# A decoder block at 128 query and 256 key positions: reordered work in the crossing and tail steps of its two attentions

### What is the reference?

```python
def block(x, ctx):                       # both (8, 128, 512), float32
    # 32 query heads, 8 key/value heads, head size 128
    x = layernorm(x + attn_causal_bias(x, w_qkv) @ w_o)
    kv = concat([ctx, x], axis=1)        # 256 keys for each sequence
    q, k, v = rms_norm(x @ Wq), rms_norm(kv @ Wk), kv @ Wv
    x = layernorm(x + softmax(q @ k.T / sqrt(128)) @ v @ Wo)
    up = lambda w, a, b: x @ tile(w, (1, 4)).T + 0.5 * x @ a.T @ b.T
    h = silu(up(w1q, a1, b1)) * up(w3q, a3, b3)      # 1376 wide
    y = h @ tile(w2q, (1, 4)).T + 0.5 * h @ a2.T @ b2.T
    return layernorm(x + y)
```

### What does the change do?

Six things are reordered or moved; no operation is added or removed.

- In the tail steps and in step 60 of the first attention, the output projection multiplies all high outputs first (8 products) and waits for the low outputs only before the last 4.
- VectorE splits the two halves of the up weights (`split_wg`) inside step 60, ahead of `inverse_sums`, and inside step 61; before, each stood at the end of steps 59 and 60.
- The residual additions of steps 2 and 3 of the first attention, and the query weight splits beside them, move into the following step, behind `low_outputs`.
- The eight context halves are loaded and split in seven steps (one, two, one, and then one in each of four steps), where they took two each in four steps.
- In `second`, VectorE's `low_probs` stands ahead of `turn_blocks_k` in every step; before, in steps 1 and 2 only.
- GpSimd takes `sum_chunks` of a later sequence after the first of its three `sum_quarters` and not after all of them.

```diff
--- before.py
+++ after.py
@@ -59,7 +59,8 @@
 LATE_PV = (2, JOIN)
 FIRST_KEYS = 4
 LATE_SUM = range(STEPS - 5, STEPS + 3)
-CONTEXT = {6: 0, 7: 1, STEPS - 8: 2, STEPS - 7: 3}
+EARLY_SUM = (3, 4)
+CONTEXT = {5: (0,), 6: (1, 2), 7: (3,), STEPS - 8: (4,), STEPS - 7: (5,), STEPS - 6: (6,), STEPS - 5: (7,)}
 O_ORDER = (2, 3, 0, 1)
 X2_LATE = 5
 
@@ -448,9 +449,8 @@
                     load_q(g + 2, b - 4)
                 if b == 3 and not last:
                     load_kv(g + 1)
-                if s + 1 in CONTEXT:
-                    load_context(2 * CONTEXT[s + 1])
-                    load_context(2 * CONTEXT[s + 1] + 1)
+                for j in CONTEXT.get(s + 1, ()):
+                    load_context(j)
                 crossing(second, g, b)
                 if b >= 4:
                     load_o(g + 1, O_ORDER[b - 4])
@@ -660,13 +660,24 @@
                         mm = pe.matmul(ps[:, B_O, :], l, r, start=j == 0 and i == 0, stop=j == a and i == 2)
                 mm.then_inc(pv_done[a], 1)
 
-            def project_out(a, g, b):
+            def project_out(a, g, b, high_first=False):
                 s = B * g + b
                 if a == 0 and peeled(g) and s == 2:
                     pe.wait_ge(dve_q[0], 6)
                 par = b % 2
+                need(pe, dve_y[a], s - 2)
+                if high_first:
+                    pe.wait_ge(act_o[a], s - 1)
+                    for n, h in enumerate(O_ORDER):
+                        tok = slice(h * S, (h + 1) * S)
+                        for i, w in enumerate((woH, woL)):
+                            pe.matmul(ps[:, B_Y, :], OH[:, par, tok], w[:, h], start=n == 0 and i == 0, stop=False)
+                    pe.wait_ge(dve_o[a], s - 1)
+                    for n, h in enumerate(O_ORDER):
+                        mm = pe.matmul(ps[:, B_Y, :], OL[:, par, h * S:(h + 1) * S], woH[:, h], start=False, stop=n == HPG - 1)
+                    mm.then_inc(o_done[a], 1)
+                    return
                 pe.wait_ge(dve_o[a], s - 1)
-                need(pe, dve_y[a], s - 2)
                 for n, h in enumerate(O_ORDER):
                     if b == 2:
                         pe.wait_ge(dve_wo if h < 2 else pool_wo, 2 * (g + G * a) + h % 2 + 1)
@@ -786,7 +797,7 @@
                     turn_norm(NORM_TURN[0][s])
                 crossing(second, g, b)
                 if live(g, b, -2):
-                    project_out(0, g, b)
+                    project_out(0, g, b, peeled(g) and s == JOIN - 1)
 
             def second(g, b):
                 s = B * g + b
@@ -821,7 +832,7 @@
                     up(0, 1)
                 if s == TAIL:
                     keep_warm(6, B_T)
-                project_out(1, g, b)
+                project_out(1, g, b, True)
                 if s <= STEPS:
                     lora_in(s - TAIL)
                 else:
@@ -1053,8 +1064,8 @@
                 if wo_step(g, b, 1) and live(g, b, 0):
                     split_wo(0, g)
                 if peeled(g) and s in CONTEXT:
-                    c = CONTEXT[s]
-                    for n in range(2):
+                    for j in CONTEXT[s]:
+                        c, n = j // 2, j % 2
                         act.wait_ge(in_c[n], 16 * (c + 1))
                         high(cH[:, c, n * HALF:(n + 1) * HALF], rawc[:, n]).then_inc(act_c, 1)
 
@@ -1384,6 +1395,9 @@
                     residual(0, (s - 1) // B, (s - 1) % B)
                 if live(g, b, -2) and not (peeled(g) and s == JOIN):
                     low_outputs(0, s - 2, b - 2)
+                if peeled(g) and s in EARLY_SUM:
+                    residual(0, g, b - 1)
+                    split_wq(g + 1, wq_block(g, b - 1))
                 if first_turn(g, b):
                     low_keys(g, b)
                 if wo_step(g, b, 2) and live(g, b, 0):
@@ -1415,9 +1429,10 @@
                 if live(g, b, -1) and not (peeled(g) and s in (STEPS, JOIN - 1)):
                     low_probs(0, s - 1)
                 crossing(second, g, b)
-                if live(g, b, -2) and not (peeled(g) and s + 1 >= LATE_SUM.start):
+                early = peeled(g) and s + 1 in EARLY_SUM
+                if live(g, b, -2) and not early and not (peeled(g) and s + 1 >= LATE_SUM.start):
                     residual(0, g, b)
-                if 0 <= wq_block(g, b) < 2 and refills(0, g):
+                if 0 <= wq_block(g, b) < 2 and refills(0, g) and not early:
                     split_wq(g + 1, wq_block(g, b))
 
             def maximum(g, b):
@@ -1454,6 +1469,8 @@
                     low_queries_keys(g, b)
                 if live(g, b, 2):
                     query_sums(g, b)
+                if peeled(g) and s == TAIL - 1:
+                    split_wg(0)
                 if peeled(g) and s == 2:
                     split_wo(w)
                 if live(g, b, 0):
@@ -1478,20 +1495,16 @@
                     turn_blocks_q(g, b)
                 if b == 4 and refills(1, g):
                     split_wkv(w + 1)
-                if peeled(g) and s in (1, 2):
+                if live(g, b, -1):
                     low_probs(1, s - 1)
                 if live(g, b, 3):
                     turn_blocks_k(g, b)
-                if live(g, b, -1) and not (peeled(g) and s in (1, 2)):
-                    low_probs(1, s - 1)
                 if peeled(g) and s in NORM_TURN[1]:
                     take_norm(NORM_TURN[1][s])
                 if live(g, b, -2):
                     residual(1, g, b)
                 if peeled(g) and STEPS - B <= s - 2 < TAIL - 3 and live(g, b, -2):
                     norm_stats(1, s - 2 - (STEPS - B))
-                if peeled(g) and TAIL - 2 <= s < TAIL:
-                    split_wg(s - TAIL + 2)
 
             def tail(g, b):
                 s = B * g + b
@@ -1513,6 +1526,7 @@
                     query_sums(g, b)
                 if s == TAIL:
                     norm_stats(1, 2)
+                    split_wg(1)
                 if s >= STEPS - 1 and s <= STEPS:
                     split_b13(s - STEPS + 1)
                 if s < STEPS:
@@ -1657,9 +1671,9 @@
                 if wq_block(g, b) in (2, 3) and refills(0, g):
                     split_wq(g + 1, wq_block(g, b))
                 if peeled(g) and s in CONTEXT:
-                    c = CONTEXT[s]
-                    for n in range(2):
-                        pool.wait_ge(act_c, 2 * c + n + 1)
+                    for j in CONTEXT[s]:
+                        c, n = j // 2, j % 2
+                        pool.wait_ge(act_c, j + 1)
                         cols = slice(n * HALF, (n + 1) * HALF)
                         low(cL[:, c, cols], rawc[:, n], cH[:, c, cols]).then_inc(pool_c, 1)
                 crossing(second, g, b)
@@ -1739,12 +1753,13 @@
             for b in range(1, B):
                 if b == 1:
                     norm_apply(1, 7)
-                for q in range(1, 4):
+                sum_quarters(b, 1)
+                if b < 3:
+                    sum_chunks(b + 5)
+                for q in (2, 3):
                     sum_quarters(b, q)
                 if b >= 2:
                     last_norm(b - 2)
-                if b < 3:
-                    sum_chunks(b + 5)
             for b in range(B - 2, B):
                 last_norm(b)
 
```

### What did one profiled run look like?

The page is one execution under the profiler, slowest core; times in us unless marked ns, Lnnn a source line. Parts: engine busy times, 40 slices in busy tenths (PEclk is TensorE's granted clock), DMA queues, the critical chain, the costliest instruction groups (busy, mean ns, idle before and its releaser), DMA issues.

```text
span 1374.0 us, 25912 instructions
## 1 busy us (share of the span) xinstructions
PE 1356.9 (99%) x7804; PEld 1192.5 (87%) x7804; DVE 1061.6 (77%) x1954; ACT 849.9 (62%) x2886; POOL 596.9 (43%) x945
## 2 busy tenths in 40 slices
PE   9999999999999999999999999999999999999998
PEld 8888888888888888888888888888888888887887
DVE  6777787878787879788677776776877877778888
ACT  6555564545454555677676676776666767666543
POOL 2232231313131325674454543554545545456865
PEclk9999999999999999999999999999999999999999
DMA  7353434343444353576676667665676667666101
GB/s 256 107 163 107 132 107 130 107 130 107 130 109 130 108 159 100 142 223 192 190 206 187 189 193 205 200 194 166 199 203 200 189 192 205 189 195 211 46 16 47
DMA packets 162951, 214.94 MB, mean 156 GB/s; under 512 B 18352, under 2 KB 115376, under 8 KB 162480
## 3 DMA queue, kind: packets, MB, share of 16 engines
q1 hardware_dynamic: 162864, 214.02, 54.5%
HBM read 133.73 MB, written 80.22 MB: 156 GB/s over the span
## 4 chain that ended last, share of the span: by engine, by line
PE 87%; DVE 6%; POOL 2%; issue 2%; ACT 2%; DMA 1%; SPq 0%; POOLq 0%; DVEq 0%; ACTq 0%
PE ps L675 23%; PE ps L600 18%; PE ps L549 12%; PE ps L578 11%; PE ps L660 9%; PE ps L634 6%; PE ps L627 3%; PE ps L727 1%; PE ps L629 1%; DVE junk L1239 1%; DVE PL L1175 1%; POOL pr L1601 1%; DMA turned_p<-pT 1%; ACT pr L941 0%; PE ps L757 0%
## 5 line engine op out<-in xcount | busy, mean ns | idle before, releaser
L1599 POOL TENSOR_TENSOR pr<-pr,rsum 128x128 f32<-128x128 f32 (+1 forms) x128 | 65.6, 512 | 660.8 <-DVE rsum L1284 660.8
L941 ACT ACTIVATE pr<-ps,nbias,qsc 128x256 f32<-128x256 f32 x256 | 141.3, 562 | 106.3 <-DVE nbias L1432 105.7
L675 PE MATMUL ps<-woH,OH 128*128 128x512 f32 x512 | 201.6, 394 | 3.6 <-DVE OL L1175 3.5
L675 PE MATMUL ps<-woL,OH 128*128 128x512 f32 x512 | 200.0, 391 | 0.0
L675 PE MATMUL ps<-woH,OL 128*128 128x512 f32 x512 | 199.4, 389 | 0.0
L1601 POOL TENSOR_SCALAR pr<-pr,rsum 128x128 f32<-128x128 f32 (+1 forms) x384 | 172.9, 468 | 0.0
L859 ACT ACTIVATE OH<-ps 128x512 fp32r<-128x512 f32 x128 | 76.8, 600 | 149.5 <-PE ps L660 149.5
L600 PE MATMUL ps<-wkH,xH 128*128 128x256 f32 x512 | 145.5, 284 | 0.0
L600 PE MATMUL ps<-wkH,xL 128*128 128x256 f32 x512 | 144.9, 283 | 0.0
L600 PE MATMUL ps<-wkL,xH 128*128 128x256 f32 x512 | 144.8, 283 | 0.0
L1028 ACT ACTIVATE pr<-sc_b,nmax 128x128 f32<-128x128 f32 x256 | 99.8, 391 | 61.6 <-DVE nmax L1375 61.6
(11 more groups left out here) (179 smaller groups left out, 4194.4 us busy)
## 6 DMA issues: line engine op xcount, KB each, us to landing
turned_p<-pT SPq DMA_DIRECT2D x244, 128.0 KB, 2.4
PT<-turned_p SPq DMA_DIRECT2D x61, 512.0 KB, 3.7
turned_qk<-qkT SPq DMA_DIRECT2D x256, 96.0 KB, 2.1
QKt<-turned_qk SPq DMA_DIRECT2D x64, 384.0 KB, 3.8
turned_p<-pT SPq DMA_DIRECT2D x256, 80.0 KB, 1.9
PT<-turned_p SPq DMA_DIRECT2D x64, 320.0 KB, 2.9
rawq<-in_wq SPq DMA_DIRECT2D x64, 256.0 KB, 3.4
rawko<-in_wo SPq DMA_DIRECT2D x64, 256.0 KB, 4.1
```

Source lines behind the costliest of these rows:

```text
L675: mm = pe.matmul(ps[:, B_Y, :], l, r, start=n == 0 and i == 0, stop=n == HPG - 1 and i == 2)
L941: x = act.activation(pr[:, h, :].rearrange("p (j k r) -> p k j r", j=2, k=4), keys, ACT.Exp, bias=nbias[:, h:h + 1], scale=qsc[:, b % 2, h ...
```

### How fast was the old version?

| what | value |
|---|---|
| median of 3 runs | 1377.14 us (1377.12 to 1377.61) |
| the profiled execution, its own time | 1375.96 us |
| its span in the profile | 1374.0 us |
| TensorE (PE) busy | 1356.9 us, 99% of the span |
| VectorE (DVE) busy | 1061.6 us, 77% |
| ScalarE (ACT) busy | 849.9 us, 62% |
| GpSimd (POOL) busy | 596.9 us, 43% |
| chain of work that ended last, PE's share | 87% (DVE 6%, POOL 2%) |

### What was expected?

TensorE was taken to bound the kernel, busy 1356.9 of 1374.0 us, so only its waits could be won. The terms 2.6 + 0.5 + 1.4 - 1.0 + 0.6 = 4.1 us gave 1373.0 us, range 1370.0 to 1376.0.

### Did it help?

The kernel needs nearly the same time, 0.32% less.

| what | before | after |
|---|---|---|
| median of 7 runs | 1377.12 us (1375.96 to 1379.14) | 1372.32 us (1371.44 to 1374.40) |
| ratio of the times | | 0.9968 (95%: 0.9956 to 0.9980), 4.4 us less (2.8 to 6.1) |
| the profiled execution, its own time | 1375.96 us | 1373.69 us |
| its span | 1374.0 us | 1371.8 us |

The two profiled executions are 2.3 us apart where the medians are 4.8 us apart: the one before is the fastest of its seven, the one after is the second slowest of its seven. So a total of the traces may not be set against a total of the times; stages have to be compared. The ratio of the times and its interval are taken over all runs and not from the medians, so 4.4 us is the figure for the gain.

A forecast was written before the change was run, and what follows sets the result against it.

The forecast's parts named there:

- The waits are a ceiling, and the steady steps hold nothing to win: TensorE's waits for low outputs, low probabilities and chunk sums, together 7.4 us, cap the gain; nothing to win in steady steps.
- Low outputs, 2.6 us in the tail and 0.5 us in the crossing: Output projection: high products cover late low parts, moved up weights take most of step 60's wait; 2.6 plus 0.5 us.
- Low probabilities, 1.4 us in the first attention: Ahead of weighted values: residuals, weight splits and context halves no longer standing ahead give 1.4 of 2.7 us.
- GpSimd becomes the limit and gives back 1.0 us: First sequence's last two quarter sums: GpSimd, idling only 1.23 and 0.29 us, limits; 1.0 us of tail gain given back.
- Chunk sums, 0.6 us: Ahead of the late transposes: GpSimd's later idle time can hold a chunk sum; 0.6 of 1.2 us of waits won.
- The way to the other side: Low probabilities before key transposes delay keys' DMA: 0.1 us in each of 60 cross-attention steps, 6 us lost, 1379 us; slower 0.06.

The follow-up runs named there:

- the tail's parts alone: Against the kernel before: only high outputs first in the tail's output projection, up weights split inside steps 60 and 61, and the earlier chunk sum; 1374.66 us, ratio 0.9985.

### Why was the prediction right, and which of its terms were not?

The forecast was 1373.0 us and the time is 1372.32 us, inside the range of 1370.0 to 1376.0 us. The main cause was named: in the tail steps TensorE stood still for low outputs, and eight products of high outputs cover that. Alone, this order of the products made the kernel 2.1 us faster (0.7 to 3.4 us). The whole change without it kept 2.6 of its 4.4 us; the intervals of those two overlap, but the four waits for low outputs came back. The sum of 4.1 us came out by luck in part: the first attention was given 1.4 us and gave nothing that can be seen, and the loop of the second attention was given nothing and gave 1.0 us in the traces. Below, a gain in starts is read from the starts of the same matmul in two traces.

- **The waits are a ceiling, and the steady steps hold nothing to win: wrong.** The list of TensorE's waits before shows nothing from 560 to 1240 us, yet taking the low probabilities ahead of the key transposes gains 1.0 us in starts between 606 and 1177 us in each of the four traces that have it, about 0.14 us in one step of every eight. In that step VectorE's second low part took 1.78 us beside a split of query weights that GpSimd had begun 0.11 us earlier; taken sooner, it took 0.69 us. The loss was hidden in overlapping matmul records, and only the distance between starts shows it: 0.26 and 0.34 us in place of 0.23 us.
- **Low outputs, 2.6 us in the tail and 0.5 us in the crossing: right in mechanism, too large.** From 1240 us on the 3.0 us of waits for low outputs fell to none. In starts, from 1253 us to the end, the order of the products is worth 1.1 us alone and 1.75 us inside the whole change (which gains 2.13 us there, and 0.38 us without this order); by time it is 2.1 and 1.8 us. The move of the up weights removed the wait of 1.1 us in step 60, as said, but TensorE waited in step 62 instead. In the crossing, high outputs first in step 60 of the first attention won 0.8 us in starts up to the projection in each trace that has it (0.1 to 0.3 us in those that have not), of which the next low probabilities took back 0.2 to 0.4 us.
- **Low probabilities, 1.4 us in the first attention: the step that failed.** With the first attention's parts alone, the crossing's among them, the kernel took 1377.26 us, ratio 1.0002 (0.9993 to 1.0012), a gain of at most 1.0 us. Moving residuals, weight splits and context halves mostly shifted the waits for low probabilities: with these parts alone they fell from 2.7 to 2.1 us, and in the trace of the whole change they rose to 4.7 us, 1.1 us of it in step 62.
- **GpSimd becomes the limit and gives back 1.0 us: wrong.** GpSimd's own work moved up with TensorE's. Ahead of the first sequence's last two quarter sums it still idles after the change, 0.91 and 0.35 us where it was 1.23 and 0.29 us, though the two sums start 1.9 us earlier:

```profile
1299.20 0.92 POOL L1650 TENSOR_TENSOR hs<-hs,mid 128x344 f32<-128x344 f32 x1 [0.91 <-DVE mid L1237]
1300.47 0.93 POOL L1650 TENSOR_TENSOR hs<-hs,mid 128x344 f32<-128x344 f32 x1 [0.35 <-DVE mid L1237]
```

With the order of the products alone, too, the 1.1 us that TensorE has won in starts by 1289 us are all kept to the end. What gave back lies earlier and on other engines: between 1262 and 1267 us the lead of the whole change over the trace before shrinks from 2.35 to 0.45 us, with waits of 0.5 us for ScalarE's exponentials and 1.1 us for VectorE's low probabilities.

- **Chunk sums, 0.6 us: half.** The two waits for them are gone (0.84 and 0.70 us in starts), but the quarter sums behind the earlier chunk sum come later and TensorE waits 1.6 us for them, which costs 1.2 us in starts. The same 1.2 us are lost in the kernel without the new order of the products, in which TensorE has won nothing from 1253 to 1289 us, so an earlier TensorE is not their cause. The net is 0.3 us.
- **The way to the other side, the keys' DMA held back in every step by the low probabilities ahead of it: did not happen in the loop.** TensorE saw it once. In step 60 the DMA queue sends the keys behind another load. Its own timeline before (start us, us of issuing):

```profile
1258.61 0.39 SPq L479 DMA_DIRECT2D apad<-in_apad  x1
1259.10 1.89 SPq L424 DMA_DIRECT2D turned_qk<-qkT  x4
1261.08 0.38 SPq L416 DMA_DIRECT2D PT<-turned_p  x1
```

and after:

```profile
1257.10 0.40 SPq L479 DMA_DIRECT2D apad<-in_apad  x1
1257.61 3.61 SPq L425 DMA_DIRECT2D turned_qk<-qkT  x4
1261.31 0.39 SPq L417 DMA_DIRECT2D PT<-turned_p  x1
```

Everything ahead of it is 1.5 us earlier after the change, but issuing the keys takes 3.61 in place of 1.89 us, so the fetch of the probabilities starts no earlier. With that order put back in step 60, and the second half of the up weights moved back too, TensorE's wait in step 62 fell from 1.12 to 0.17 us. With low probabilities first as the only change the wait was 0.87 us, and that kernel's trace lost 0.8 us in starts from 1253 us to the end, most of what it had won in the loop.

What stays open: the order of the products (2.1 us) and the loop (1.0 us in the traces, 1.0 us by time with an interval of -0.3 to 2.2 us) account for 3.1 of the 4.4 us. The rest is no larger than the width of these intervals and was not assigned.

### What carries over to other kernels?

Where one operand of an accumulation arrives later than the other, put every product of the early operand ahead of the wait; here this hid 0.3 to 0.5 us of idle time in each of four steps, without an added instruction. Then look at the next wait on the same engine: of a lead of 2.35 us in step 61, 1.9 us were lost one step later, 1.6 us of it as waits for work of other engines. And compare the starts of the same matmuls in two traces, stage by stage: that shows gains which the wait list hides and scatter that the totals mix in.

### What did the hardware show that was not expected?

The same stretch differs by more from one execution to the next than most parts of this change are worth: at 606 us, of two kernels that change nothing up to there one was 0.73 us ahead of the trace before and the other 2.51 us behind it.

Two operations that ran at the same time on VectorE and GpSimd did not both keep their length. A low part of the probabilities that began 0.11 us behind GpSimd's split of query weights took 1.78 to 1.80 us, and the split 1.34 to 1.36 us; a low part that began 0.22 us ahead of it took 0.68 or 0.69 us, and the split 1.61 to 1.63 us. This is so in seven passes of each of the eight traces, four with either order.

Issuing four DMAs of keys took 1.74 to 2.0 us in about nine of ten steps. In step 60, behind the load of 256 KB, it took 3.5 to 3.9 us in the three traces in which the low probabilities of that step stand ahead of the key transposes, and 1.85 to 1.94 us in the five with the old order, though in one of these (the tail's parts alone) the next issue took 1.45 in place of 0.4 us. It is not the only such place: between 600 and 710 us issues of over 3 us stand in every trace, that of the kernel before among them. What holds the queue was not found out.
